# The first unit's queries copied straight to their rows, and a reordered prologue

**Trace summary.** The page is one execution under the profiler, slowest core; times in us unless marked ns, Lnnn a source line. Parts: engine busy times, 40 slices in busy tenths (PEclk is TensorE's granted clock), DMA queues, the critical chain, the costliest instruction groups (busy, mean ns, idle before and its releaser), DMA issues.

```text
span 539.8 us, 13251 instructions
## 1 busy us (share of the span) xinstructions
PE 469.2 (87%) x4884; PEld 244.2 (45%) x4884; DVE 433.7 (80%) x1117; ACT 391.6 (73%) x733; POOL 209.5 (39%) x435
## 2 busy tenths in 40 slices
PE   0787538899999999999899999999989999799756
PEld 0333213345454554645555554555546555334423
DVE  5776636898898898989799899989988899717474
ACT  0584332467898998989799899989988677669234
POOL 6810066775534534354253435344433510300030
PEclk9999555759999999999899999999999999979958
DMA  4004899799968868896867889788696600000011
GB/s 123 1 0 145 244 310 356 251 298 279 329 205 273 242 226 255 252 317 207 263 216 239 238 258 318 220 270 248 217 265 220 197 4 1 4 2 1 0 39 39
DMA packets 82282, 102.19 MB, mean 189 GB/s; under 512 B 4891, under 2 KB 78331, under 8 KB 82219
## 3 DMA queue, kind: packets, MB, share of 16 engines
q1 hardware_dynamic: 81426, 100.86, 59.9%
q10 hardware_dynamic: 792, 0.50, 0.4%
HBM read 61.52 MB, written 39.44 MB: 187 GB/s over the span
## 4 chain that ended last, share of the span: by engine, by line
PE 55%; DMA 19%; DVE 19%; issue 4%; ACT 1%; SPq 1%; POOL 1%; DVEq 0%; ACTq 0%
PE ps L1266 16%; DMA q<-max_row 13%; PE ps L1243 10%; PE ps L1252 9%; DVE far_max L1031 6%; PE ps L1225 6%; PE ps L1149 4%; DMA qe_dram<-qe_stage 4%; DVE score_copy L1028 3%; PE ps L1209 2%; PE ps L1283 2%; DVE bias L898 1%; PE ps L1125 1%; PE ps L1139 1%; PE ps L1167 1%
## 5 line engine op out<-in xcount | busy, mean ns | idle before, releaser
L810 ACT ACTIVATE probs<-ps 128x512 f32<-128x512 f32 x512 | 278.9, 613 | 53.1 <-PE ps L1252 52.7
L1225 PE MATMUL ps<-k,q 48*128 48x256 bf16 (+3 forms) x928 | 190.9, 298 | 8.9 <-DVE near_max L1028 8.1
L1031 DVE TENSOR_REDUCE far_max<-ps 128x1 f32<-128x512 f32 x256 | 174.6, 687 | 16.2 <-PE ps L1225 13.5
L1028 DVE CUSTOM_DVE_ANT_0 score_copy<-ps,bias 128x512 bf16<-128x512 f32 x256 | 166.0, 685 | 26.1 <-PE ps L1225 17.0
L1243 PEld LDWEIGHTS ps<-ident,bias 64*128 64x128 f32 x1408 | 126.3, 141 | 121.5 <-ACT probs L810 94.8
L1252 PE MATMUL ps<-q,k 51*128 51x384 bf16 (+3 forms) x896 | 175.8, 290 | 0.0
L1243 PE MATMUL ps<-ident,bias 64*128 64x64 f32 x1408 | 163.6, 234 | 12.4 <-DMA q<-max_row 11.1
L1266 PE MATMUL ps<-probs,v_all 128*32 128x512 f32 x1024 | 138.5, 613 | 0.2 <-ACT probs L810 0.2
L803 ACT COPY qe_stage<-ps 128x512 f32<-128x512 f32 x128 | 73.9, 584 | 43.9 <-PE ps L1209 28.2
L621 POOL TENSOR_SCALAR_AFFINE_SELECT bias<-bias 128x384 f32<-128x384 f32 (+1 forms) x64 | 37.0, 578 | 133.0 <-DMA bias<-qe_dram 132.9
L1225 PEld LDWEIGHTS ps<-k,q 48*128 48x128 bf16 x928 | 73.9, 96 | 23.2 <-DVE near_max L1028 13.2
(11 more groups left out here) (102 smaller groups left out, 359.9 us busy)
## 6 DMA issues: line engine op xcount, KB each, us to landing
bias<-qe_dram SPq DMA_DIRECT2D x64, 768.0 KB, 6.8
qe_dram<-qe_stage SPq DMA_DIRECT2D x64, 512.0 KB, 7.8
q<-q_rows SPq DMA_DIRECT2D x32, 192.0 KB, 7.3
k<-k_rows SPq DMA_DIRECT2D x32, 102.0 KB
bias<-in_x SPq DMA_DIRECT2D x2, 512.0 KB, 6.0
out<-bias SPq DMA_DIRECT2D x4, 256.0 KB, 2.5
q_rows<-bias SPq DMA_DIRECT2D x1, 768.0 KB, 3.6
q_rows<-late_rows SPq DMA_DIRECT2D x1, 768.0 KB, 4.9
```

Of the source, the lines that this page charges most:

```text
L810: act.activation(probs[:, 4 * (n % 2) + t, :], ps[:, from_bank, :], ACT.Exp).then_inc(t_freed, 1)
L1028: dve.tensor_tensor_reduce(score_copy[:, t, :], ps[:, from_bank, :], bias[:, s, h, qt, :], 1.0, -3.0e38, ALU.add, ALU.max, near_max[:, par ...
L1031: dve.tensor_reduce(far_max[:, par, tile:tile + 1], ps[:, from_bank, :], AX_X, ALU.max).then_inc(s_freed, 1)
L1225: yield pe.matmul(ps[:, entry[1], P * place:P * (place + count)], q_set[rows, s, h, P * qt:P * qt + P], k_set[rows, ks, variant, P * kt:P ...
```

**Starting point.**

- time, median of 3 runs: 547.4 us (542.85 to 550.59)
- the profiled execution: time, span: 541.8 us, 539.8 us
- busy PE, DVE, ACT, POOL: 87%, 80%, 73%, 39% of the span
- DMA bytes: 102.19 MB, 189 GB/s
- PE busy from 0 to 40 us, 140 to 160 us: 22.10 us, 19.34 us

**Task.**

```python
x = x + 0.5 * ffn(layernorm(x))
x = x + attention(layernorm(x))
x = x + 0.5 * ffn(layernorm(x))

def ffn(x):            # M=64 channels, 16 hidden values each
    s = x @ Win + bin_
    h = relu(s[..., None] * W1 + b1)
    return (einsum('btmh,mh->btm', h, W2) + b2) @ Wout + bout

def attention(x):      # H=16 heads of 8, G=4 key groups, T=1024
    scores = q @ k.T / sqrt(8) + einsum('bhqd,kqd->bhqk', q, E[clip(k - q)])
    return (softmax(scores) @ v) @ Wo.T
```

**Modification.** The first unit's queries are copied from the split parts straight into q_set, by twelve small transfers on the queues of SP and ACT. The stores to q_rows come behind the first staging store, and q_rows has another layout. In the prologue ScalarE's staging of unit 0 comes ahead of the rest of the second FFN pass, whose hidden values lie in another buffer. VectorE prepares the position table behind the third LayerNorm. The second batch's transposes and the first half of its query projection come ahead of the score slots, the rest of the projections inside of them. GpSimd's work is put in another order.

```diff
+        q_rows = nc.dram_tensor("q_rows", [B, len(Q_PART), P, T], BF16, kind="Internal").ap()
+        hidden = [probs] * 2 + [qe_stage[:, 0]...] * 2
+        def first_queries(eng, base, i):
+            for r in range(len(Q_PART)):
+                if Q_PART[r] == i:
+                    rows = base + HD * r
+                    eng.dma_start(q_set[rows:rows + HD, 0, :, :], q_split[0][0:2 * HD, i, :]).then_inc(first_loaded, 16)
...
             for i in range(3):
                 sp.wait_ge(q_split_step, (1, 3, 4)[i])
-                store_q(0, i)
+                first_queries(sp, 0, i)
             for i in range(3):
                 sp.wait_ge(k_split_step, (1, 3, 4)[i])
                 store_k(0, i)
-            sp.wait_ge(q_stored, PARTS_STORED)
-            load_q(0)
-            load_q(1)
+            store_qe(0, 0)
+            for i in range(3):
+                store_q(0, i)
+            for quarter in range(1, 4):
+                store_qe(0, quarter)
             sp.wait_ge(k_stored, PARTS_STORED)
             sp.wait_ge(pads_written, 48)
             load_k(0, 0)
             load_k(0, 1)
+            sp.wait_ge(q_stored, PARTS_STORED)
+            load_q(1)
+            load_skewed(0, 0)
+            load_skewed(0, 1)
             load_q(2)
             for quarter in range(4):
-                store_qe(0, quarter)
-            load_skewed(0, 0)
-            load_skewed(0, 1)
+                store_qe(1, quarter)
             load_q(3)
-            for quarter in range(4):
-                store_qe(1, quarter)
...
 # gpsimd
             rstd_of(0)
-            rstd_of(1)
             for j in range(max(PE_UNITS)):
+                if j == 3:
+                    rstd_of(1)
                 pool.tensor_scalar(w2_diag[:, j, :], ...)
...
             for quarter in range(4):
                 keep_last(0, quarter)
-            rstd_of(3)
-            for quarter in range(4):
-                keep_last(1, quarter)
+            pool.wait_ge(first_loaded, 16 * 2 * len(Q_PART))
             pool.wait_ge(q_stored, PARTS_STORED)
             clear_rest(0, 0)
             pool.wait_ge(k_stored, PARTS_STORED)
             pool.wait_ge(pads_written, 48)
             clear_rest(0, 1)
+            rstd_of(3)
+            for quarter in range(4):
+                keep_last(1, quarter)
             for quarter in range(4):
                 fix(0, quarter)
...
             for v in range(UNITS):
+                if v == 0:
+                    max_rests(1)
                 ... fix(v + 2, ...)
-                if v + 1 < UNITS:
+                if 1 < v + 1 < UNITS:
                     max_rests(v + 1)
...
 # scalar
             scale_q(0)
             shift_k(0)
-            relus(1, ACT_ORDER[1][ACT_FIRST:])
+            for i in range(3):
+                act.wait_ge(q_split_step, (1, 3, 4)[i])
+                first_queries(act, HB, i)
...
-            for j in range(Q_FIRST):
+            for j in range(QT):
                 stage_qe(j)
+            relus(1, ACT_ORDER[1][ACT_FIRST:])
+            for j in range(QT, Q_FIRST):
+                stage_qe(j)
+            xn_t_copy(3)
...
 # vector
-            moments(0, x_in[0])
-            moments(1, x_in[1])
+            layer_norm(0, x_in[0])
+            layer_norm(1, x_in[1])
+            xn_t_copy(1)
+            dve.wait_ge(channels_loaded, 16)
+            hidden_sum(0)
+            g_total(0)
+            residual(0, x1_of[0])
+            layer_norm(2, x1_of[0])
             ... position table, first half
+            xn_t_copy(2)
             ... position table, second half
-            normalised(0, x_in[0])
-            normalised(1, x_in[1])
-            ... (the lines that now stand above)
...
 # tensor
             project_v(0)
-            hidden_sum(1, range(PE_FIRST, PE_UNITS[1]))
...
             for j in range(8):
                 qe(j)
+            hidden_sum(1, range(PE_FIRST, PE_UNITS[1]))
             widen(1)
             for j in range(8, Q_FIRST):
                 qe(j)
+            transposes(3)
             pe.wait_ge(v_ready, QT)
+            project_q(1, [0])
 # in a slot
-                if n == -S_LEAD:
-                    transposes(3)
-                if n == -S_LEAD + 2:
-                    project_q(1)
-                if n == -S_LEAD + 3:
-                    project_k(1)
-                if n == -S_LEAD + 4:
-                    project_v(1)
+                    if t == 1:
+                        second_batch(n)    # one matmul group of slots -11 to -7
```

More of the change, by code:

```diff
@@ L197, in sem @@
             return ctx.enter_context(nc.semaphore(name))
-        q_rows = nc.dram_tensor("q_rows", [B, KS, H, T], BF16, kind="Internal").ap()
+        q_rows = nc.dram_tensor("q_rows", [B, len(Q_PART), P, T], BF16, kind="Internal").ap()
         k_rows = nc.dram_tensor("k_rows", [B, KM, 2, G, T], BF16, kind="Internal").ap()
@@ L278, in macaron_attention @@
         xn[1], xn_t[1] = tiles(2), part(2, T)
-        hidden = qe_stage[:, 0].rearrange("p t w -> p (t w)").rearrange("p (j t) -> p j t", j=4)
+        hidden = [probs] * 2 + [qe_stage[:, 0].rearrange("p t w -> p (t w)").rearrange("p (j t) -> p j t", j=4)] * 2
         hidden_dve = part(1, ACT_UNITS * BANK).rearrange("p (j t) -> p j t", j=ACT_UNITS)
@@ L355, in macaron_attention @@
         v_ready = sem("v_ready")
+        first_loaded = sem("first_loaded")
         q_stored = sem("q_stored")
@@ L430, in store_q @@
                 rows, times = rows_of(Q_PART, i)
-                dst = q_rows[b].rearrange("(r d) a t -> (d a) r t", d=HD)[:, rows, :]
+                dst = q_rows[b, rows].rearrange("r p t -> p r t")
                 src = q_split[b][:, i, :].rearrange("p (o t) -> p o t", o=1).broadcast_to([P, times, T])
@@ L447, in load_q @@
                 for base in (0, HB):
-                    sp.dma_start(q_set[base:base + KS, s, :, :], q_rows[u // QT, :, 2 * (u % QT):2 * (u % QT) + 2, :]
-                                 ).then_inc(q_loaded[s], 16)
+                    sp.dma_start(q_set[base:base + KS, s, :, :],
+                                 q_rows[u // QT, :, 2 * HD * (u % QT):2 * HD * (u % QT) + 2 * HD, :]
+                                 .rearrange("r (d h) t -> r d (h t)", h=2)).then_inc(q_loaded[s], 16)
             def load_k(group, half):
@@ L596, in _ @@
             pool.wait_ge(rows_loaded, 16)
-            for dst, a, b in ((wq, at_q, at_k), (wk, at_k, at_v)):
-                pool.tensor_copy(dst.rearrange("p (d h) -> p d h", d=HD), w_row[:, a:b].rearrange("p (h d) -> p d h", d=HD)
-                                 ).then_inc(w_sorted_ready, 1)
+            pool.tensor_copy(wq.rearrange("p (u d h) -> p u d h", d=HD, h=2),
+                             w_row[:, at_q:at_k].rearrange("p (u h d) -> p u d h", d=HD, h=2)).then_inc(w_sorted_ready, 1)
+            pool.tensor_copy(wk.rearrange("p (d h) -> p d h", d=HD), w_row[:, at_k:at_v].rearrange("p (h d) -> p d h", d=HD)
+                             ).then_inc(w_sorted_ready, 1)
             rstd_of(2)
@@ L742, in relus @@
                             act.wait_ge(h_used, n - 3)
-                        dst, done = hidden[:, n % 4, :], h_by_act
+                        dst, done = hidden[r][:, n % 4, :], h_by_act
                     else:
@@ L831, in slot @@
                 if n == -S_LEAD + 1:
-                    xn_t_copy(3)
+                    scale_q(1)
                 if n == -S_LEAD + 3:
-                    scale_q(1)
-                if n == -S_LEAD + 4:
                     shift_k(1)
@@ L1087, in slot @@
                     unit_max((n + S_LEAD) // QT)
-                if n == -S_LEAD:
-                    xn_t_copy(3)
-                if n == -S_LEAD + 5:
+                if n == -S_LEAD + 6:
                     place_v(1)
@@ L1148, in hidden_sum @@
                     pe.wait_ge(h_by_act, n + 1)
-                    pe.matmul(ps[:, FFN_HIDDEN[r], :], w2_diag[:, j, :], hidden[:, n % 4, :],
+                    pe.matmul(ps[:, FFN_HIDDEN[r], :], w2_diag[:, j, :], hidden[r][:, n % 4, :],
                               start=(j == 0), stop=(j == PE_UNITS[r] - 1)).then_inc(h_used, 1)
@@ L1161, in widen, with project_q, project_k @@
                         last.then_inc(y_in_psum, 1)
-            def project_q(b):
+            def project_q(b, some=range(2)):
                 pe.wait_ge(w_sorted_ready, 2)
                 copied(B + b)
-                for c in range(2):
+                for c in some:
                     pe.matmul(ps[:, Q_BANKS[b][c], :], wq, xn_t[b][:, c * BANK:(c + 1) * BANK],
                               start=True, stop=True).then_inc(q_in_psum, 1)
-            def project_k(b):
-                for c in range(2):
+            def project_k(b, some=range(2)):
+                for c in some:
                     if K_BANKS[b][c] in Q_BANKS[b]:
@@ L1175, in project_k, with project_v, second_batch @@
                               start=True, stop=True).then_inc(k_in_psum, 1)
```

(31 more changed lines are left out.)

**Effect.** Change in run time: +2.4%.

The kernel became slower: 557.73 us (557.08 to 559.42, 4 runs) against 545.2 us for the kernel before (4 runs on the same chip), a ratio of 1.0239, 95% interval 1.0195 to 1.0282: slower without doubt, by about 2%. The profiled execution's span is 556.2 us against 539.8.

What follows compares the result with a forecast made beforehand. One chain up to the row maxima at 115.4 us was taken to bound the kernel, later slots running at their own pace. Terms of 3.3, 4.5 and about 2 us sum to 9.8: 547.4 - 9.8 = 537.6 us, range 530 to 546.

Steps and rivals of the forecast that it cites:

- Second term: First queries' way from split to load: direct copies from both queues land them about 5 us earlier; 4.5 us kept.
- First term: VectorE's position table, ahead of the normalisation: moved behind the third LayerNorm it falls into VectorE's gaps, gaining 3.3 us.
- Third term: Score slots: the second batch's first query projection leaves them, of a pair that takes 3.71 us; about 2 us gained.
- The premise: Chain up to the row maxima at 115.4 us: time won before 115 us moves the end one for one.
- The way to the other side: Query stores delay unit 0's staging stores and bias-row clearing, ScalarE's copies the second FFN pass: gain eaten up, 550 us.

**Why the prediction was wrong.**

Forecast were 537.6 us, a gain of 9.8 us in three terms. Measured were 557.7 us.

**The main cause of the loss is the new route of the queries, not the new order of the engines' work.** The route is direct copies for the first unit, a new layout of the rows in DRAM, and a new order of SP's issues. The kernel before with this route alone was slower by 3.7% (1.0368, interval 1.0295 to 1.044), more than the whole change's 2.4%; with the second batch's transposes and projections moved alone it was at 1.0039 (0.9992 to 1.0087). With the direct copies taken out of the change and the old order of issues put back, so that only the layout was left of the route, the time was at 1.0119 (1.0033 to 1.0205), no more than the layout costs by itself (1.0212, 1.0087 to 1.0336).

How the route loses is read from the traces. Ahead of the first row maxima, from which the first exponents are made, the 16 DMA engines have 55 to 61 us of work to do in every trace, counted from 40 us on. The kernel before begins it as soon as the first part of the queries is split, at 47 us, with big stores, and leaves the DMA engines unbusy for 12.7 us. The change sends small copies first: SP needs 4.43 us to issue its six, the query stores begin at 56.85 us in place of 46.99, and from 46 to 58 us 1.2 MB are moved in place of 2.8. What was hidden beside the split and the first load, the 1.5 MB of stores and the loads of queries and keys, now stands between the staging of the position bias and its skewed load from DRAM. The DMA engines are unbusy for 24.2 us, and the first row maxima are issued 12.7 us later. SP's issuing grew as well: from 46 us to that point it took 58.9 us for 50 transfers, 36.7 us for 46 before. The direct copies are 4.2 us of that; most of the rest is that the same issues took longer, for a reason that no run shows: ten skewed loads 11.6 us and not 3.6, eight key loads 13.6 and not 9.5.

- **Second term, 4.5 us from the direct copies.** This is the step that failed. Its first half held: the first staging matmuls came at 54.7 us instead of 59.3. I charged half a microsecond for the stores that would fall together with the staging; in truth the lead ended with the staging of unit 0, the first pair of heads. Unit 1's queries, which had come with the same group of loads before, were used at 82.0 us, and its staging stores began at 83.7 us instead of 75.3. An earlier first matmul was counted as an earlier end, where the transfers behind it came later. The late loads of unit 1 alone are not the cost: with them issued earlier in the kernel after, its queries were used at 71.96 us and the time was no better (1.0283), and issued late in the kernel before they cost nothing that can be measured (1.0025, 0.9974 to 1.0076).
- **What I did not price: the way the load is written.** The new layout makes the load's source 6 blocks of 8 rows where it was 48 rows in one stride. Put alone into the kernel before, the new layout cost 2.1% (1.0212, interval 1.0087 to 1.0336): while such loads are in flight the DMA share is 0.38, with the old form 0.90 to 1.00. The Trainium skill, page "DMA: Bandwidth & Descriptors", section "Why a DMA increments its semaphore by 16 and not by 1", says that a transfer runs on the largest number of engines up to 16 that divides the slowest dimension of both its sides. Estimates by this rule of the Trainium skill are 6 engines of 16 for 6 and 48 rows, a share of 0.375, and 3 engines for the 51 rows of a key load, a share of 0.19; the traces agree, with 0.38 and 0.20.
- **First term, 3.3 us from the position table.** It came to nothing: the query split began at 47.15 us instead of 46.27. VectorE began the hidden sums 4.4 us earlier (17.99 against 22.41 us) and lost it in two places. First it met GpSimd's two sums of x and the bias. The timeline of the kernel after, VectorE and GpSimd, and behind it the same three operations in the kernel before:

```profile
21.55 6.27 DVE L958 SCALAR_TENSOR_TENSOR bias<-bias,w_chan 128x512 f32<-128x512 f32 x3
21.74 5.53 POOL L594 TENSOR_TENSOR bias<-bias,bout 128x1024 f32<-128x1024 f32 x2
```

```profile
27.64 2.46 DVE L936 SCALAR_TENSOR_TENSOR bias<-bias,w_chan 128x512 f32<-128x512 f32 x3
```

  Three operations took 6.27 us beside GpSimd and 2.46 us without it. Before, these sums of GpSimd had met another operation (2.14 us, where its like took 0.55). The first batch's hidden sums took 13.5 us after and 11.3 us before: 2.2 us lost. The Trainium skill, page "SBUF — State Buffer", section "Who interferes with whom", says that a VectorE instruction with two SBUF inputs contends with a GpSimd instruction that reads SBUF; the trace agrees. Second, TensorE, which had run ahead to the same sum, waited 4.49 us for it and came back at half its clock. Timeline and windows (PE busy, clock) of the kernel after:

```profile
31.61 2.74 PE L1177 MATMUL ps<-w_chan,bias 64*128 64x128 f32 x16 [4.49 <-DVE bias L966]
34.28 8.50 PE L1168 MATMUL ps<-probs,w_diag 128*128 128x512 f32 x14
```

```profile
28.00:31.00 3.00, 0.00 (x0) 1.00 0.00 0
31.00:34.00 3.00, 2.39 (x16) 0.66 0.00 0
34.00:38.00 4.00, 4.00 (x7) 0.50 0.00 0
```

  And in the kernel before:

```profile
33.86 1.68 PE L1158 MATMUL ps<-w_chan,bias 64*128 64x128 f32 x16 [1.28 <-DVE bias L944]
...
35.47 6.43 PE L1149 MATMUL ps<-qe_stage,w_diag 128*128 128x512 f32 x14
```

  These two groups took 1.68 and 6.43 us there, after a wait of 1.28 us, at a clock of 1.00: 3.1 us lost.
- **Third term, 2 us from the projections.** They did leave the stretch that I had named, but for a place ahead of the first scores: with this part alone the first row maxima came 3.5 us later, and the time stayed (1.0039).
- **The premise, that time won or lost ahead of the first exponents moves the end one for one.** In the change it held nearly: 13.8 us at the first row maxima, 14.7 at the last, 16.4 at the end. It is no rule. With the second batch's part alone, and with loads issued late in the kernel before, the first row maxima came 3.5 and 5.3 us later and the time stayed; with the loads of queries issued earlier in the kernel after they came 4.4 us earlier and the time was no better.
- **The way to the other side**, that delayed stores eat up the gain, was named in the right direction and priced at 550 us, 7.7 us too little; its mechanism is not borne out in full: in the kernel after the query stores come 10 us late, but with them issued right behind the copies, and unit 1's loads ahead, the loss stayed (1.0268).

What stays open: no single part of the new route could be taken out to get the loss back. With SP's order of loads mended the change was at 1.0283, with stores and loads mended at 1.0268, with the old layout at 1.0358, and with order and layout both mended at 559.97 us against 546.8. The last two needed 24 direct copies in place of 12, which hold SP for 8.8 us, so they don't clear the layout and the order of the rest. All losing kernels but the one with the layout alone and the one with the old route share the direct copies issued ahead of the big stores, a DMA share of 0.10 to 0.54 from 46 to 58 us (0.82 before), and at least 56.9 us of issuing on SP. That the copies' issues are what holds the stores back is read from the timelines; the copies with nothing moved behind them, on a queue that has nothing else to issue, were not tried. Whether SP's issuing sets the pace, or grows because the DMA engines are behind, was not tested either: no run moved transfers from SP to another queue. Nor do the first row maxima alone give the time: two kernels that had them earlier than the change (119.04 and 120.81 us) were no faster. Their lead was gone by the row maxima of the third unit, which VectorE made 12.1 and 15.1 us later than in the kernel before, and 13.4 us later in the change.

**What to carry to other kernels.**

When the DMA engines are nearly full ahead of the point that sets the end, count what they still have to move and when it begins; a shortcut for one small transfer that makes the big ones begin later can lose more than it wins, as here. Count also what one queue has to issue, and whether an issue still takes as long as it did. Look at a load's share of the DMA engines after every change of layout: the same 192 KB in 6 blocks of 8 rows had 0.38 of them, in one stride of 48 rows 0.90 to 1.00. And an operation brought forward is worth what it meets there: ask which engine's work it will now collide with, and who will stand idle waiting for the next.

**What the runs showed of the hardware.**

- A small copy from SBUF to SBUF cost its queue 0.72 to 0.74 us from issue to issue, on SP as on ACT, with 32 KB (six in 4.43 us) as with 16 KB (twelve in 8.76 us on SP, 8.62 us on ACT).
- The issue of the same four skewed loads took SP 8.3 us in the kernel after (0.45, 0.96, 3.87 and 3.02) and 1.4 us in the kernel before (0.36 each, with waits for the stores between them); why was not tested.
- Key loads, of 51 rows, held a DMA share of 0.20 at 72 and 73 GB/s in the two traces in which they were seen alone.
- Three VectorE operations took 6.27 us beside GpSimd's sums and 2.46 us without them.
